# Last chain reordered (root, gate, norm, moves), third kept-back norm in wide operations, second group's queries in the first border

**Profile.** How to read it: one execution, slowest core, us unless ns; L and a number is a source line. 1 busy time by engine, 2 the same in 40 slices (tenths; PEclk the granted TensorE clock), 3 DMA queues, 4 the chain that set the end, 5 groups by cost and what they waited for, 6 DMA issues and landing times.

```text
span 1753.9 us, 21083 instructions
## 1 busy us (share of the span) xinstructions
PE 1638.1 (93%) x7912; PEld 855.8 (49%) x7912; DVE 1188.7 (68%) x1854; ACT 657.4 (37%) x1535; POOL 281.6 (16%) x377
## 2 busy tenths in 40 slices
PE   6999999799999999899999998999899898987968
PEld 3555544455555444455554445555444454433423
DVE  1233200367997995569988955799899576999741
ACT  2466420226664212246662222466431226212111
POOL 1100000123111001322110011221100132036020
PEclk9999999899999999999999999999999998999989
DMA  8001012143121124341112233510132343232221
GB/s 272 6 30 53 19 48 80 68 138 99 38 61 50 64 84 143 102 135 46 38 59 75 76 129 96 161 46 9 47 101 83 117 115 111 64 105 77 69 90 45
DMA packets 76914, 142.46 MB, mean 81 GB/s; under 512 B 16688, under 2 KB 26800, under 8 KB 76816
## 3 DMA queue, kind: packets, MB, share of 16 engines
q1 hardware_dynamic: 61664, 105.51, 18.9%
q0 software_dynamic: 11776, 31.70, 6.4%
q10 hardware_dynamic: 3376, 3.93, 0.7%
HBM read 117.26 MB, written 23.86 MB: 80 GB/s over the span
## 4 chain that ended last, share of the span: by engine, by line
PE 74%; DVE 16%; issue 4%; ACT 3%; ACTq 1%; DMA 1%; POOL 0%; DVEq 0%; POOLq 0%
PE bank L346 42%; PE bank L533 12%; PE bank L660 7%; PE bank L388 4%; DVE C L1399 3%; PE bank L380 3%; PE bank L400 2%; DVE sm L1336 1%; PE bank L626 1%; DVE C L1575 1%; DVE C L1391 1%; PE bank L611 1%; DVE SX L1399 1%; DVE C L1408 1%; DVE YB L1417 1%
## 5 line engine op out<-in xcount | busy, mean ns | idle before, releaser
L1399 DVE TENSOR_TENSOR_SCAN C<-XA,C 128x896 f32<-128x896 f32 x112 | 228.8, 2043 | 3.7 <-ACT XA L1091 0.5
L533 PE MATMUL bank<-ring,HT 128*112 128x512 f32 x512 | 222.3, 592 | 0.0
L1336 DVE CUSTOM_DVE_ANT_0 sm<-bank,maskb 112x375 f32<-112x375 f32 x256 | 124.3, 543 | 133.6 <-PE bank L380 133.1
L346 PE MATMUL bank<-ctx_t,Wk 128*128 128x375 f32 x512 | 195.2, 506 | 13.9 <-DMA Wk<-in_wk 12.5
L346 PE MATMUL bank<-SX,ring 128*128 128x448 f32 (+2 forms) x544 | 195.9, 519 | 4.1 <-issue 4.1
L346 PE MATMUL bank<-Wv,ctx_t 128*125 128x512 f32 x384 | 180.9, 596 | 0.4 <-ACT C L1057 0.4
L388 PEld LDWEIGHTS bank<-ident,sm 112*125 112x125 f32 x768 | 124.1, 190 | 105.6 <-ACT sm L1072 44.1
L1078 ACT ACTIVATE probT<-bank 125x336 f32<-125x336 f32 x256 | 114.3, 446 | 159.3 <-PE bank L388 157.6
L1072 ACT ACTIVATE sm<-sm,nm 112x375 f32<-112x375 f32 x256 | 153.4, 599 | 2.7 <-DVE nm L1336 2.7
L533 PEld LDWEIGHTS bank<-ring,HT 128*112 128x112 f32 x512 | 90.6, 177 | 127.2 <-issue 127.2
L346 PEld LDWEIGHTS bank<-SX,ring 128*128 128x128 f32 x544 | 100.5, 190 | 96.9 <-issue 94.0
(11 more groups left out here) (181 smaller groups left out, 2317.1 us busy)
## 6 DMA issues: line engine op xcount, KB each, us to landing
ring<-in_stream SPq DMA_DIRECT2D x64, 1024.0 KB, 5.4
ctx_t<-in_ctxT SPq DMA_DIRECT2D x16, 750.0 KB, 4.7
rkw_scratch<-HT POOLq DMA_DIRECT2D x32, 224.0 KB, 4.3
rkw<-rkw_scratch POOLq DMA_DIRECT2D x24, 224.0 KB, 3.1
HT<-in_x SPq DMA_DIRECT2D x16, 224.0 KB, 5.2
X<-in_x SPq DMA_DIRECT2D x16, 224.0 KB, 5.1
rkw_scratch<-YB POOLq DMA_DIRECT2D x16, 224.0 KB, 3.1
v_scratch<-HT POOLq DMA_DIRECT2D x16, 224.0 KB, 5.6
```

The costliest lines, as they stand in the source:

```text
L346: last_ = nc.tensor.matmul(out_ap, pairs[k][0], pairs[k][1], start=(k == 0), stop=(k == len(pairs) - 1))
L533: last_ = nc.tensor.matmul(bank[SC[b]][0:LQ, :], HT[:, c, b * LQ:(b + 1) * LQ], w[:, c, :], start=(m == 0 and c == 0), stop=(m == 3 and c ...
L1336: nc.vector.tensor_tensor_reduce(out=sm[0:LQ, slot, :], in0=tile(name)[0:LQ, 0:LK], in1=maskb[:, n % 2, :], scale=-SCALE, scalar=3.0e38, o ...
L1399: own.step(nc.vector.tensor_tensor_scan(out=part, data0=wrep[:, i % 2, :], data1=part, initial=0.0, op0=ALU.mult, op1=ALU.add))
```

**Old kernel.**

| | us |
|---|---|
| three runs | 1757.83, 1761.23, 1768.81 |
| median | 1761.23 |
| the profiled execution | 1756.24 |
| its span | 1753.9 |
| PE busy | 1638.1 (93%) |
| DVE busy | 1188.7 (68%) |
| ACT busy | 657.4 (37%) |
| POOL busy | 281.6 (16%) |

**Task.**

```python
def _L0_xattn_ref(...):                    # cross attention and MLP
    x = layer_norm(hidden_states, ln1_w, ln1_b)
    q = (x @ q_w + q_b) ...; k = (ctx @ k_w + k_b) ...; v = (ctx @ v_w + v_b) ...
    hidden = softmax(mask(q k^T * scale)) v @ cproj_w + cproj_b + residual
    y = layer_norm(hidden, ln2_w, ln2_b)
    return hidden + gelu(y @ fc_w + fc_b) @ proj_w + proj_b

def _block(x, state, ...):                 # recurrence (RWKV)
    xa = _ln(x, ln1_w, ln1_b); sx = shifted xa - xa
    xk, xw, xv, xr, xg = xa + sx * (maa_stack + tanh((xa + sx * maa_x) @ maa_w1) @ maa_w2)
    w = exp(-exp(time_decay + tanh(xw @ td_w1) @ td_w2)); r, k, v from xr, xk, xv; g = silu(xg @ Wg.T)
    for every t:  a = k_t v_t; out = r_t (u * a + s); s = a + w_t * s
    x1 = x + (groupnorm(out) * gn_w + gn_b) * g @ Wo.T
    xc = _ln(x1, ln2_w, ln2_b); sx2 = shifted xc - xc
    xk2 = xc + sx2 * ffn_maa_k; xr2 = xc + sx2 * ffn_maa_r
    return x1 + sigmoid(xr2 @ Wfr.T) * (square(relu(xk2 @ Wfk.T)) @ Wfv.T)
```

**Change tried.** In the first group, the four queries of the second group leave `mlp(0)` and go into `border(0)`, among the transposes, on PE and on ACT. The new `mlp_first` does the three finished pictures' columns of all four channels around the output projection, and the last picture's columns behind its transposes; those two use banks 2 and 3. The table `AHEAD` moves chunk 2's norm from 12 to 13 and puts its four key products into 14; ACT's norm and moves, DVE's outputs of chunk 1 and mixes of chunk 2 come one channel earlier; POOL makes the chunk's four deviations in four operations on four columns (`last_stds`) in place of twelve. At the end ACT loads the table of the root by an operation on a constant, takes the root behind two of the four sigmoids, and takes turns between norms and moves. `gate(4)` multiplies channel by channel with a signal for each, and the first output product waits for each.

```diff
@@ -83,7 +83,7 @@
          10: [("fv", 1, 0), ("fv", 1, 1)], 11: [("fv", 1, 2), ("fv", 1, 3)],
-         12: [("ln", 2)], 14: [("fk", 2, 0), ("fk", 2, 1)], 15: [("fk", 2, 2), ("fk", 2, 3)],
+         13: [("ln", 2)], 14: [("fk", 2, at) for at in range(4)],
          RS: [(kind, 2, at) for kind in ("fr", "fv") for at in range(4)]}
@@ -497,6 +499,9 @@
                 weigh(n, E - 1)
+                if g == 0:
+                    mlp_first()
+                    return
                 if g + 1 < NG:
@@ -520,9 +525,38 @@
                        ("FC", g, 0), first)
+                mlp_rest(g, 1)
+            def mlp_first():
+                n, w, cut = GB - 1, weights(0, ("fc", 0)), (GB - 1) * LQ
+                for b in range(GB - 1):
+                    evacuated(pe, ("TY", b))
+                first = [wide() for e in range(E)]
+                def columns(e, lo, hi):
+                    return product(bank[first[e]][:, lo:hi], [(w[:, c, e * P:(e + 1) * P], YT[:, c, lo:hi])
+                                                              for c in range(E)])
+                columns(0, 0, cut)
+                evacuated(pe, ("RD", n))
+                k = opened(SC[0])
+                closed(out_proj(k), ("WC", n), k)
+                for e in range(1, E):
+                    columns(e, 0, cut)
+                k = opened(SC[1])
+                pe.wait_ge(xn_ready["ln2"], n + 1)
+                rows_to_cols(k, xn[:, 1, :], ("TY", n))
+                evacuated(pe, ("TY", n))
+                for e in range(E):
+                    closed(columns(e, cut, T), ("FC", 0, e), first[e])
+                mlp_rest(0, E)
+            def mlp_rest(g, made):
                 for m in range(4):
                     channels_out([("FC", g, 4 * m + e) for e in range(E)], weights(g, ("fc", m)), YT,
-                                 lo=1 if m == 0 else 0)
+                                 lo=made if m == 0 else 0)
                     piece_done(g, ("fc", m))
@@ -547,13 +581,25 @@
                 k = wide()
-                closed(product(bank[k][0:LQ, :], [(C[0][:, c, b * LQ:(b + 1) * LQ], w[:, c, :]) for c in range(E)]),
-                       ("WO", g - 1, b), k)
+                for c in range(E):
+                    if g == NG and b == 0:
+                        pe.wait_ge(og_ready, NG + c)
+                    last_ = product(bank[k][0:LQ, :], [(C[0][:, c_, b * LQ:(b + 1) * LQ], w[:, c_, :])
+                                                       for c_ in range(E)], c, c + 1)
+                closed(last_, ("WO", g - 1, b), k)
 
...
                 if g == 0:
+                    pre_cols(g, 0)
                     for b in range(GB):
-                        pre_cols(g, b)
+                        evacuated(pe, ("TX", GB + b))
+                    query(1, 0)
+                    pre_cols(g, 1)
+                    pre_cols(g, 2)
+                    query(1, 1)
+                    pre_cols(g, 3)
+                    query(1, 2)
+                    query(1, 3)
                     return
@@ -737,7 +783,6 @@
                     w = weights(g, ("wo", NG - 1))
-                    pe.wait_ge(og_ready, g)
                     for b in range(GB):
@@ -871,6 +916,22 @@
 
+            def last_stds(k):
+                at = slice((k % 2) * GB, (k % 2 + 1) * GB)
+                pool.wait_ge(var_ready["post"], k * GB + GB)
+                nc.gpsimd.tensor_scalar(vare["post"][:, at], mv["post"][:, at, 1], EPS, None, ALU.add
+                                        ).then_inc(eps_added["post"], GB)
+                pool.wait_ge(eps_added["post"], k * GB + GB)
+                nc.gpsimd.tensor_tensor(rstd["post"][:, at], vare["post"][:, at],
+                                        half[0:LQ, :].to_broadcast([LQ, GB]), ALU.pow
+                                        ).then_inc(rstd_ready["post"], GB)
+                pool.wait_ge(rstd_ready["post"], k * GB + GB)
+                nc.gpsimd.tensor_tensor(shift[:, at], mv["post"][:, at, 0], rstd["post"][:, at], ALU.mult
+                                        ).then_inc(shift_made, 1)
+                pool.wait_ge(shift_made, 1)
+                nc.gpsimd.tensor_scalar(shift[:, at], shift[:, at], -1.0, None, ALU.mult).then_inc(shift_ready, GB)
             def last_std(k):
@@ -970,7 +1031,7 @@
                         elif i == 11:
-                            last_std(2)
+                            last_stds(2)
                         elif i == 15:
@@ -1136,10 +1197,10 @@
                 heads_out(n)
-                if g + 1 < NG:
+                if 0 < g < NG - 1:
                     for e in range(E):
                         query(g + 1, e)
-                else:
+                elif g == NG - 1:
                     late_gate(NG - 2, E - 1)
@@ -1169,10 +1230,15 @@
                 for b in range(GB):
+                    if g == 0 and b in (1, 3):
+                        query(1, b // 2)
                     cols_out(("LN", "pre", g, b), lambda e: XA[:, e, b, 1:LQ + 1], "r_ln1_w", "r_ln1_b")
-            def last_norm(k):
-                for b in range(GB):
+                if g == 0:
+                    query(1, 2)
+                    query(1, 3)
+            def last_norm(k, lo=0, hi=GB):
+                for b in range(lo, hi):
                     act.wait_ge(shift_ready, k * GB + b + 1)
@@ -1180,10 +1246,10 @@
 
-            def last_cols(k):
+            def last_cols(k, lo=0, hi=GB):
                 if k > 0:
                     act.wait_ge(ck_ready, k * 5)
-                for b in range(GB):
+                for b in range(lo, hi):
                     cols_out(("LN", "post", k, b), lambda e: XF[:, e, b, 1:LQ + 1], "r_ln2_w", "r_ln2_b")
@@ -1292,15 +1358,20 @@
                             last_gate(1, 2 * (i - 11), 2 * (i - 11) + 2)
+                        if i == 12:
+                            last_norm(2)
                         elif i == 13:
-                            last_norm(2)
-                        elif i == 14:
                             last_cols(2)
                     last_keys(2)
-                    last_gate(2)
+                    last_gate(2, 0, 2)
+                    nc.scalar.activation(ahead[:, :], epsc[:, :], ACT.Sqrt)
                     group_std(p)
-                    last_norm(NG - 1)
-                    last_cols(NG - 1)
+                    last_gate(2, 2)
+                    for b in range(GB):
+                        last_norm(NG - 1, b, b + 1)
+                        if b > 0:
+                            last_cols(NG - 1, b - 1, b)
+                    last_cols(NG - 1, GB - 1, GB)
                     last_keys(NG - 1)
@@ -1519,8 +1590,12 @@
                                                      ALU.mult, ALU.add))
-                own.settle()
-                nc.vector.tensor_tensor(C[0][:, :, :], C[0][:, :, :], GT[:, :, :], ALU.mult).then_inc(og_ready, 1)
+                    if g == NG:
+                        own.settle()
+                        nc.vector.tensor_tensor(C[0][:, e, :], C[0][:, e, :], GT[:, e, :], ALU.mult).then_inc(og_ready, 1)
+                if g < NG:
+                    own.settle()
+                    nc.vector.tensor_tensor(C[0][:, :, :], C[0][:, :, :], GT[:, :, :], ALU.mult).then_inc(og_ready, 1)
 
@@ -1675,9 +1750,9 @@
                             last_stats(2)
-                        elif i in (13, 14):
-                            last_out(1, 2 * (i - 13), 2 * (i - 13) + 2)
-                        elif i == 15:
+                        elif i in (12, 13):
+                            last_out(1, 2 * (i - 12), 2 * (i - 12) + 2)
+                        elif i == 14:
                             last_mixes(2)
```

2 lines of the change are left out of this document (added).

**Effect.** Run time went down by 1.1%.

| us | median | lowest and highest | runs |
|---|---|---|---|
| before, timed beside it | 1762.68 | 1757.83 to 1768.81 | 4 |
| changed | 1743.42 | 1742.19 to 1745.55 | 4 |

The ratio is 0.9894, with a 95% interval from 0.9874 to 0.9914: about 19 us. The median lies 1.4 us inside the gainful end of the predicted range (1742 to 1760), and the gain is beyond the 7 to 13 us of the forecast and the 13 to 17 us of its next rival. The profiled execution of the changed kernel took 1744.57 us (span 1742.2) against 1756.24 (span 1753.9): 11.7 us less. The same kernel timed once more on another occasion gave 1748.14, ratio 0.9927 (0.9912 to 0.9941), so one median tells less than its interval claims.

What follows compares the result with a forecast made beforehand. TensorE, busy 93% of 1753.9 us, was taken as the bound, with time only in its waits. Terms -3.4, -0.35, -4.2 and -1.8 gave -9.8: 1746.5 from the profile, 1751.5 from the median; forecast 1750, range 1742 to 1760.

Steps and rivals of the forecast that it cites:

- its next rival: Rival that the clock pays more, with no fall at the last sum: gain 13 to 17 us, about 1745; chance 0.13.
- First MLP, -8.6: First group's MLP: PE starts at 211.0 and reaches the second projection at 230.3 instead of 238.88, 8.6 us sooner.
- Border, +4.7 and 0.5 for the clock: First border: queries cost 12.04 us, 7.3 covered, so W1 ends 4.7 us later; 0.5 added for a clock fall.
- Third norm, -0.35: Third norm a channel sooner: gate and value products end at 1671.0 instead of 1671.34; bounds +1.5 and -2.6.
- Root, 0: Root in the tail: comes 4.1 us sooner, but the gate stands behind the last value product, so worth 0.
- Gate, -4.2: Last gate by channels: output products end 4.9 us sooner if the clock stays high, 3.6 if it falls; 4.2 taken.
- Moves, -1.8: Last chain on ACT: norms and moves in turns end at 1701.0 against 1702.87, 1.8 us sooner; bounds -1 and -2.7.
- The third rival: Rival stated with the experiments, for the whole kernel: it only had a better clock by chance; no chance given.

Runs made afterwards that it cites:

- the second profile: The changed kernel itself, unaltered, timed and profiled once more against more runs of the kernel before: 1748.14 us, ratio 0.9927.
- the third norm alone: Kernel before with only the third norm's wide POOL operations, norm, moves, mixes and outputs a channel sooner, key products ahead of channel 14: 1758.53 us, ratio 0.9978.
- the twelve small operations: Changed kernel with the third norm's deviations again in twelve small POOL operations instead of four wide ones: 1752.13 us, ratio 0.9951.
- the border alone: Kernel before with only the second group's queries moved into the first border and the first MLP's columns in two cuts: 1757.76 us, ratio 0.9969.
- both: Changed kernel with the moved queries in other PSUM banks and one chunk 2 gate product ahead of the last channel's sum: 1742.75 us, ratio 0.9902.

**Why the prediction was right, and where its steps were off.**

The forecast of 1750 with gains of 7 to 13 us held for the profiled executions (11.7) and for the touched stages (10.6 and 9.0); the medians gained 19 and 12.5. The range was kept, but partly by luck: in the first profile the border cost 2.6 us more than forecast, and the first MLP, the third norm and the gate gave 0.9, about 2 and 0.55 more; without these opposite misses the sum would not have come out at 10.6 for 9.8. By steps:

- **First MLP, -8.6: -9.5.** Start 210.93 (forecast 211.0), waits 1.62 and 1.54 (1.6 and 1.85). What was mis-sized is the piece of 112 columns: 0.141 us, 4.5 for 32; they took 3.83. The unit prices left out the last piece's tail of 0.17, the 12.41 that they were taken from still had it; from start to start it is 12.25, which leaves 0.12 for a piece. By the Trainium skill (TensorE: Matmul & The Clock Gate, LDWEIGHTS) they would be 3.4 us, an estimate from its 107 ns a load; the trace lies between, nearer to the page. That a split pays less than its columns is right in both.
- **Border, +4.7 and 0.5 for the clock: +7.8 in one profile, +4.9 in the other** (9.31 - 1.53 and 6.45 - 1.53). The waits are as said (1.63 for ACT; the second one, 0.82, for ACT's move of the query). The step that failed is "+0.5 for it, since most of these stretches are now full": the fall costs 2.9 us where it comes (6.11 for the 3.25 of the second profile), more than the 2.0 to 2.4 read from before, and it came behind the very wait that I had counted. The other side of it was right: W1's products are 4.04 instead of 5.57 (forecast 4.3). Net of both places -1.6 (20.71 + 19.48 + 3.97 against 30.07 + 10.17 + 5.50), against -3.4; my bound was -1.5. In the second profile, -2.8: the border's fall is gone, and 1.7 of it came back at the MLP's first product.
- **Third norm, -0.35: about -2.4, and -0.7 in two other profiles.** The sentence "with a clock fall it ends near 1643.5" was a choice that this profile didn't make: the wait came (3.37, forecast about 4), the fall didn't, and the value given as the far bound, -2.6, is nearly what was measured. In the third norm alone and in the second profile the fall did come (4.97 and 4.96). DVE's end slipped by the 0.85 that was forecast, and this is luck: it came by a product of 4.53 us beside POOL's adds, where the forecast had a wait. POOL was a little quicker than forecast (1584.2 is 1587.2 in the old instants, forecast 1589), which nobody waited for.
- **Root, 0: 0.** Shown from both sides. On the cost of the table switch the Trainium skill (ScalarE: Activation LUTs, What ACT_TABLE_LOAD costs) has 2.66 us with a drain; here the next activation starts 1.29 to 1.30 us behind the load's start in each load read here, and the measurement decides. The sum doesn't change.
- **Gate, -4.2: -4.75.** PE waits 2.96 us, not 2.0, because the first multiply takes 1.56 beside POOL's add instead of the 0.63 of the next three. The size is right by the other term: the products run at full clock from early on (14.57, where the forecast allowed up to 16.7). In the second profile they took 15.65 and the gain is 3.7, in that of the twelve small operations 16.96 and 2.4, less than the forecast's lower end.
- **Moves, -1.8: -1.86.** ACT's rows are as drawn: a move of 1.45, a norm, a move, a norm, two moves, no gap.
- **From profile to median.** I set the profiled 1756.24 against the median 1761.23 and took a value between. The profile of before was at the quick end of its spread: over 45 timed runs of it the median is 1761.27 and the mean granted clock 0.973, the profile's was 0.975. Over those runs the time goes with the mean clock, 1.4 us for each 0.001 (correlation -0.89). The changed kernel's first four runs had 0.983, its next six 0.980. Part of the clock is lost where no edit reaches: from 58 to 80 us it was 0.92 in the profile of before, 1.00 and 0.92 in the two of the changed kernel, and 0.77 in those of the border alone and of both.

What stays open: by its ratio each part gained 0.5 to 3.2 us more than its touched stages gave in the profile (the border 5.5 against 2.7, the third norm 3.9 against 0.7, the gate 5.3 against 4.75, the moves 3.7 against 1.9, and the root 1.4 against 0). By the difference of the medians it is less (3.3, 2.5, 4.8, 3.6 and 1.7), and most of the rest lies within the intervals. The third rival, a better clock by chance, is out for the waits that went; for the clock's own share of the stages, and for this rest, it is not. No run tells why the kernel before should be the unlucky one.

**What to carry to other kernels.**

Edits that each take a few microseconds off a wait on the path add up, and each could be counted here from rows to within a microsecond, except where the clock decides (the border was missed by 2.6 us, the third norm by 2). What couldn't be counted is whether a wait of 1.6 to 3.6 us costs the clock, so such a term needs both ends in the sum, not a middle. Work moved into a hole should have its own PSUM banks: sharing those of the hole's other work turned 13.9 us into 16.6 by waits alone, and into 18.3 to 19.7 in the profiles in which the clock fell too. And a result whose reader stands behind another wait on its own engine is worth nothing however early it is made: here the root, whose reader, the gate, stands behind the last value product.

**What was unexpected of the hardware.**

The clock falls are not set by the program alone: two profiles of one kernel show them at different places (6.11 and 3.25 us for the same eight pieces, 2.50 and 4.16 for another eight). One fall cost 2.0 to 2.8 us by the rows of before, and 1.7 to 3.1 in these. On POOL, two adds of 512 columns took 4.53 us in one place and 2.52 in another; operations on four columns took 0.25 to 2.72 us, those on one column 0.21 to 2.44. The width doesn't set their price. In the kernel before, those beside DVE's statistics of a picture took 0.22 to 0.57 us and those beside its products and scans 1.66 to 2.32. The other side pays as well: DVE's product of 1776 columns took 4.53 us beside POOL's adds and 2.00 elsewhere, one multiply of 448 columns 1.56 and 0.63. No run varied this by itself.
